# Moving attention's steps by sixteenths of a slot, and reordering the statements within one

**Trace summary.** The page is one execution under the profiler, slowest core; times in us unless marked ns, Lnnn a source line. Parts: engine busy times, 40 slices in busy tenths (PEclk is TensorE's granted clock), DMA queues, the critical chain, the costliest instruction groups (busy, mean ns, idle before and its releaser), DMA issues.

```text
span 1233.0 us, 25541 instructions
## 1 busy us (share of the span) xinstructions
PE 1168.1 (95%) x8905; PEld 879.7 (71%) x8905; DVE 972.6 (79%) x1881; ACT 762.0 (62%) x1507; POOL 497.9 (40%) x375
## 2 busy tenths in 40 slices
PE   8988999999999988999999999999999999999996
PEld 4455556555565655555557899999999999999982
DVE  4678776756657888775767889899888999999976
ACT  3456555555664644455564477787777887777841
POOL 1122212102122111201100148887888778788740
PEclk9999999989999998999999999999999999999999
DMA  9570000000000000003004179999999999999988
GB/s 349 172 302 1 2 18 2 10 9 2 15 10 10 9 1 22 1 10 95 29 14 141 25 225 299 289 302 302 292 295 306 299 297 296 298 301 294 298 231 290
DMA packets 75167, 189.95 MB, mean 154 GB/s; under 512 B 11544, under 2 KB 12184, under 8 KB 74832
## 3 DMA queue, kind: packets, MB, share of 16 engines
q1 hardware_dynamic: 44704, 116.27, 28.0%
q0 software_dynamic: 28672, 71.32, 23.5%
q10 hardware_dynamic: 1712, 1.32, 0.3%
HBM read 136.36 MB, written 52.51 MB: 153 GB/s over the span
## 4 chain that ended last, share of the span: by engine, by line
PE 71%; DVE 13%; DVEq 4%; issue 3%; DMA 3%; ACT 3%; POOL 0%; SPq 0%; POOLq 0%; ACTq 0%
PE ps L1328 22%; PE ps L1367 12%; PE ps L1147 8%; PE ps L1314 5%; PE ps L1177 4%; PE ps L1132 4%; PE ps L1060 4%; PE ps L1092 4%; DVE nmax L1610 3%; PE ps L1117 2%; DMA acc_dram<-y,slots 1%; PE ps L1032 1%; PE ps L1164 1%; DMA wq<-in_wq_t 1%; PE ps L1195 1%
## 5 line engine op out<-in xcount | busy, mean ns | idle before, releaser
L730 POOL DMA_INDIRECT acc_dram<-y,slots x128 | 252.2, 1971 | 74.1 <-issue 47.9
L1610 DVE TENSOR_REDUCE nmax<-ps 128x1 f32<-128x512 f32 (+3 forms) x304 | 191.3, 656 | 95.3 <-PE ps L1096 52.4
L839 ACT ACTIVATE probs<-ps 128x512 f32<-128x512 f32 (+1 forms) x320 | 159.0, 554 | 87.2 <-PE ps L1132 86.3
L681 POOL TENSOR_SCALAR_AFFINE_SELECT probs<-probs 128x512 f32<-128x512 f32 x64 | 44.3, 691 | 376.7 <-ACT probs L839 376.6
L715 POOL DMA_INDIRECT xg<-h_dram,slots x128 | 130.7, 1021 | 84.4 <-DVE slots L1801 40.5
L1092 PE MATMUL ps<-kpad,qpT 128*128 128x512 f32 (+3 forms) x384 | 146.7, 450 | 15.5 <-DVE nmax L1610 13.4
L1328 PE MATMUL ps<-x_hi,e_gu_hi 128*112 128x256 f32 (+1 forms) x768 | 120.1, 278 | 0.0
L1132 PE MATMUL ps<-qT,kT 98*128 98x512 f32 (+1 forms) x320 | 115.1, 437 | 5.0 <-ACT probs L839 4.8
L1328 PE MATMUL ps<-x_hi,e_gu_lo 128*112 128x256 f32 (+1 forms) x768 | 119.6, 278 | 0.0
L1812 DVE TENSOR_TENSOR e_gu_lo<-e_gu,e_gu_hi 128x1408 fp32r<-128x1408 f32 x64 | 103.8, 1622 | 11.0 <-ACT e_gu_hi L960 9.9
L1328 PE MATMUL ps<-x_lo,e_gu_hi 128*112 128x256 f32 (+1 forms) x768 | 109.9, 279 | 0.0
(11 more groups left out here) (238 smaller groups left out, 2375.1 us busy)
## 6 DMA issues: line engine op xcount, KB each, us to landing
e_gu<-in_gate_up SPq DMA_DIRECT2D x64, 704.0 KB, 7.3
e_d<-in_w_down SPq DMA_DIRECT2D x64, 224.0 KB, 4.7
acc_dram<-h SPq DMA_DIRECT2D x2, 4608.0 KB, 26.0
e_d<-in_w_down SPq DMA_DIRECT2D x64, 128.0 KB, 5.4
wmod_b<-in_wmod SPq DMA_DIRECT2D x2, 2048.0 KB, 22.0
xg<-h_dram SPq DMA_DIRECT2D x16, 256.0 KB, 7.0
acc_a<-acc_dram SPq DMA_DIRECT2D x8, 512.0 KB, 10.0
acc_b<-acc_dram SPq DMA_DIRECT2D x8, 512.0 KB, 7.7
```

Of the source, the lines that this page charges most:

```text
L730: pool.indirect_dma_start(out=acc_dram[a], out_offset=bass.IndirectOffsetOnAxis(ap=slots[:, at:at + 1], axis=0), in_=y[e % 2][:, h, :], in ...
L839: act.activation(probs[:, n % PROBS, 2 * pr:2 * pr + 2, off:CW], unit_bank(2 * n + pr)[:, :, off:CW], ACT.Exp).then_inc(s_exp, 1)
L1610: dve.tensor_reduce(nmax[:, 1 if lo else 0, first:first + heads], max_view(n, heads, hi - lo), AX.X, ALU.max, negate=True).then_inc(s_max, 1)
```

**Starting point.**

- Time, median of 3: 1230.19 us (1229.79 to 1232.54)
- Profiled execution, span: 1233.0 us
- PE busy: 1168.1 us (95%)
- DVE busy: 972.6 us (79%)
- ACT busy: 762.0 us (62%)
- POOL busy: 497.9 us (40%)
- DMA, mean: 154 GB/s

**Reference program.**

```python
mod = (silu(c) @ wmod).reshape(2, 6, 1, -1)            # sa, ca, ga, sb, cb, gb
h = layernorm(x) * (1 + ca) + sa
q, k, v = h @ Wq.T, h @ Wk.T, h @ Wv.T                 # 16 heads of q, one of k and v
q, k = rmsnorm(rope(q), w_qn), rmsnorm(rope(k), w_kn)
attn = softmax(where(causal, q @ k.T * scale, min))
x = x + ga * (rmsnorm(attn @ v, w_pre) @ Wo.T)
h = layernorm(x) * (1 + cb) + sb
scores = sigmoid(h @ router.T)                         # top 8 of 64 experts, capacity 256 rows
moe = sum over experts of weight * (silu(buf @ gate) * (buf @ up)) @ down
x = x + gb * (moe + shared_mlp(h))
```

**Modification.** Three things are given otherwise. Where a chunk's steps start (`STEPS_FROM`, from 6 everywhere to 4 for chunk 2) and its divisions (`DIVIDED`) have a table by chunk, and `MOVED` shifts a part of one tile by up to three sixteenths. Some places that hold for all tiles move (`AT`, `CHUNK_AT`, `FIRST_AT` and the like). In the loops of POOL, ACT, PE and DVE the statements of one `m` stand in another order. The second phase is as it was. Since `stack_out` is issued where `stack` is, its entry in `AT` is not read.

```diff
+        STEPS_FROM = [6, 6, 4, 6, 6, 6, 6, 6]
+        STEPS_OVER = [32, 32, 32, 32, 32, 32, 32, 32]
+        DIVIDED = [4, 4, 2, 4, 4, 4, 4, 2]
...
-                start = (CT * q + CT) * H + OFFSET + lag
+                start = (CT * q + CT) * H + STEPS_FROM[q] + lag
...
-                    if start + n * CT * H // (NG * keys(q)) == m:
+                    if start + n * STEPS_OVER[q] // (NG * keys(q)) == m:
...
-        STATS_AT = 10, 4 * H + 4, 8 * H + 4
+        STATS_AT = 11, 4 * H + 3, 8 * H + 3
...
-        COUNT_AT = (NT // 2 + 1) * H + 1, (NT // 2 + 5) * H + 1, route_at(2, 0) + 6, route_at(3, 0) + 6
+        COUNT_AT = (NT // 2 + 1) * H + 2, (NT // 2 + 5) * H + 1, route_at(2, 3) + 6, route_at(3, 0) + 6
...
-        HOT, HOT_LAST = (25, 36, 47, 57), (17, 21, 25, 29)
-        PLACE, PLACE_LAST = (28, 39, 50, 60), (20, 24, 28, 32)
+        HOT, HOT_LAST = (26, 36, 44, 57), (17, 21, 25, 29)
+        PLACE, PLACE_LAST = (28, 39, 50, 61), (20, 23, 28, 33)
...
         AT = {"normalise": -42, "turn_x": -38, "modulate": -37, "project_kv": -28, "project_q": -26,
-              "key_value_out": -27, "query_out": -23, "squares": -22, "rotate": -15, "head_rms": -11, "split": -9,
+              "key_value_out": -27, "query_out": -23, "squares": -22, "rotate": -14, "head_rms": -11, "split": -9,
               "second_high": -8, "pack": -4, "pack_keys": -3, "pack_out": -4, "keys_out": -3, "end_max": 16,
-              "stack": 16, "stack_out": 16}
-        CHUNK_AT = {"gram": 11, "mean_square": 11, "row_rms": 12}
-        FIRST_AT = {"project": 12, "residual": 16, "rstd": 18, "shift": 21, "turn": 23, "rows": 23, "logits": 25,
+              "stack": 16, "stack_out": 14}
+        MOVED = {"normalise": (0, 0, 0, 0, 0, 0, 0, 0, 0, 0, 0, 0, 0, 0, 0, 0),
+                 "turn_x": (-3, 0, 0, 0, 0, 0, 0, 0, 0, 0, 0, 0, 0, 0, 0, 0),
...
+                 "project_kv": (0, -1, 0, 0, 0, 0, 0, 0, 0, 0, 0, 0, 0, 0, 0, 0),
...
+                 "query_out": (-1, 0, 0, 0, 0, 0, 0, 0, 0, 0, 0, 0, 0, 0, 0, 0),
...
+                 "rotate": (0, 1, 0, 0, 0, 0, 0, 0, 0, 0, 0, 0, 0, 0, 0, 0),
+                 "head_rms": (0, 1, 0, 0, 0, 0, 0, 0, 0, 0, 1, 0, 0, 0, 0, 0),
+                 "split": (0, 0, 0, 0, 0, 0, 0, 0, 0, 0, 0, -1, 0, 0, 0, 0),
+                 "second_high": (0, 0, 0, 0, 1, 0, 0, 0, 0, 0, 1, 0, 0, 0, 0, 0),
+                 "pack": (0, 0, 0, 0, 0, 0, 0, 0, 0, 0, 1, 0, 0, 0, 0, 0),
+                 "pack_keys": (0, 0, 0, 0, 0, 0, 0, 0, 0, 0, 1, 0, 0, 2, 0, 1),
+                 "pack_out": (0, 0, 0, 0, 0, 0, 1, 0, 0, 0, 1, 0, 0, 2, 0, 0),
+                 "keys_out": (0, 0, 0, 0, 0, 0, 0, 0, 0, 0, 1, 0, 0, 2, 0, 1),
+                 "end_max": (0, 0, 0, 0, 0, 0, 0, 0, 0, 0, 0, 0, 0, 0, 0, 1),}
+        CHUNK_AT = {"gram": 11, "mean_square": 11, "row_rms": 15}
+        FIRST_AT = {"project": 14, "residual": 16, "rstd": 20, "shift": 21, "turn": 23, "rows": 23, "logits": 25,
                     "out": 25}
-        SECOND_AT = {"project": 26, "residual": 27, "rstd": 29, "shift": 30, "turn": 35, "rows": 35, "logits": 36,
+        SECOND_AT = {"project": 26, "residual": 27, "rstd": 30, "shift": 33, "turn": 35, "rows": 35, "logits": 36,
                      "out": 37}
-        CLOSE_FIRST_AT = {"project": 13, "residual": 18, "rstd": 20, "shift": 22, "turn": 24, "rows": 25,
-                          "logits": 26, "out": 26}
-        CLOSE_SECOND_AT = {"project": 15, "residual": 18, "rstd": 20, "shift": 22, "turn": 25, "rows": 27,
+        CLOSE_FIRST_AT = {"project": 13, "residual": 13, "rstd": 20, "shift": 21, "turn": 24, "rows": 23,
+                          "logits": 25, "out": 25}
+        CLOSE_SECOND_AT = {"project": 17, "residual": 18, "rstd": 20, "shift": 22, "turn": 24, "rows": 25,
                            "logits": 27, "out": 30}
...
-            found = [(*divmod(m - AT[part] - n, H), n) for n in range(steps)]
-            return [(t, n) for t, rest, n in found if rest == 0 and 0 <= t < NT]
+            found = [(t, m - AT[part] - MOVED[part][t] - t * H) for t in range(NT)]
+            return [(t, n) for t, n in found if 0 <= n < steps]
...
-                        if m == (CT * q + CT) * H + OFFSET + H // 2 * (g + 1) + LAG + 2:
+                        if m == (CT * q + CT) * H + STEPS_FROM[q] + STEPS_OVER[q] * (g + 1) // NG + DIVIDED[q]:
```

More of the change, by code:

```diff
@@ L475, in build_program @@
-        FIRST_AT = {"project": 12, "residual": 16, "rstd": 18, "shift": 21, "turn": 23, "rows": 23, "logits": 25,
+              "stack": 16, "stack_out": 14}
+        MOVED = {"normalise": (0, 0, 0, 0, 0, 0, 0, 0, 0, 0, 0, 0, 0, 0, 0, 0),
+                 "turn_x": (-3, 0, 0, 0, 0, 0, 0, 0, 0, 0, 0, 0, 0, 0, 0, 0),
+                 "modulate": (0, 0, 0, 0, 0, 0, 0, 0, 0, 0, 0, 0, 0, 0, 0, 0),
+                 "project_kv": (0, -1, 0, 0, 0, 0, 0, 0, 0, 0, 0, 0, 0, 0, 0, 0),
+                 "project_q": (0, 0, 0, 0, 0, 0, 0, 0, 0, 0, 0, 0, 0, 0, 0, 0),
+                 "key_value_out": (0, 0, 0, 0, 0, 0, 0, 0, 0, 0, 0, 0, 0, 0, 0, 0),
+                 "query_out": (-1, 0, 0, 0, 0, 0, 0, 0, 0, 0, 0, 0, 0, 0, 0, 0),
+                 "squares": (0, 0, 0, 0, 0, 0, 0, 0, 0, 0, 0, 0, 0, 0, 0, 0),
+                 "rotate": (0, 1, 0, 0, 0, 0, 0, 0, 0, 0, 0, 0, 0, 0, 0, 0),
[7 more added lines that the diff above has]
+                 "end_max": (0, 0, 0, 0, 0, 0, 0, 0, 0, 0, 0, 0, 0, 0, 0, 1),}
@@ L688, in _ @@
             for m in range(FIRST * H, END):
+                for q in chunk_due(m, "row_rms"):
+                    row_rms(q)
+                for k, at in enumerate(STATS_AT, 2):
+                    if m == at + STATS[k][1] - STATS[k][0] + 1:
+                        tiles_rstd(k)
+                for tile, _ in tile_due(m, "rstd"):
+                    tile_rstd(tile)
                 for q, g, kt in steps_at(m):
@@ L691, in _ @@
                         causal(q, g, kt)
[L692 to L695, removed]
                 for tile, _ in due(m, "head_rms"):
                     head_rms(tile)
-                for k, at in enumerate(STATS_AT, 2):
-                    if m == at + STATS[k][1] - STATS[k][0] + 1:
-                        tiles_rstd(k)
             row_rms(CLOSE)
@@ L896, in _ @@
                     exponentials(q, g, kt)
+                for t, n in stack_due(m):
+                    stack_out(t, n)
                 for q, g, kt in steps_at(m, LAG):
@@ L899, in _ @@
                         copy_out(q, g)
-                for t, n in stack_due(m):
-                    stack_out(t, n)
                 for t, _ in due(m, "key_value_out"):
                     key_value_out(t)
+                for t, _ in tile_due(m, "rows"):
+                    rows_T(t)
                 for t, _ in due(m, "query_out"):
                     query_out(t)
+                if m == route_at(3, ROUTED - 1):
+                    store_weights(3)
                 for t, _ in due(m, "squares"):
@@ L909, in _ @@
                     normalise(t)
+                for t, _ in due(m, "modulate"):
+                    modulate(t)
+                for t, _ in tile_due(m, "out"):
+                    logits_out(t)
                 for t, _ in due(m, "second_high"):
                     second_high(t)
-                for t, _ in due(m, "modulate"):
-                    modulate(t)
+                if m == (NT + 1) * H:
+                    shared_up_hi()
                 for t, _ in due(m, "pack_out"):
@@ L917, in _ @@
                     keys_out(t)
[L918 to L921, removed]
                 for t in range(3 * RT):
@@ L925, in _ @@
                             weigh(t, half)
-                if m == (NT + 1) * H:
-                    shared_up_hi()
                 for b in range(B):
@@ L930, in _ @@
                         shared_down_hi(b)
-                if m == route_at(3, ROUTED - 1):
-                    store_weights(3)
             def rows_hi(n, p):
@@ L1262, in _ @@
             for m in range(FIRST * H, END):
-                t, h = divmod(m, H)
                 if m == H:
                     pe.wait_ge(s_late, 80)
+                t, h = divmod(m, H)
                 if 0 <= t < NT:
@@ L1274, in _ @@
                     modulation_rows(MOD_AT.index(m))
-                for tile, n in stack_due(m):
-                    stack(tile, n)
+                for tile, _ in due(m, "turn_x"):
+                    if tile:
+                        turn_x(tile)
                 for tile, n in due(m, "project_kv", 2):
@@ L1279, in _ @@
                     project_kv(tile, 2 * n + 1)
+                for tile, n in stack_due(m):
+                    stack(tile, n)
                 for tile, n in due(m, "project_q", KC):
                     project_q(tile, n)
-                for tile, _ in due(m, "turn_x"):
-                    if tile:
-                        turn_x(tile)
                 for tile, _ in due(m, "pack"):
                     pack(tile)
+                for q in chunk_due(m, "gram"):
+                    gram(q)
```

(21 more changed lines are left out.)

**Forecast.** PE was taken to bound attention, with 42.87 us idle. Some 9 us of four waits go and collisions give back 3 to 4, leaving 5 to 6 off 1230.19: 1225 us, range 1216 to 1234.

**Effect.** Run time went down by 1.0%.

The changed kernel takes 1219.03 us, the median of four runs (1216.97 to 1219.76). The kernel before stands beside it with 1231.37, and the ratio is 0.9899 with a 95% interval of 0.9884 to 0.9913. By the two medians it is 12.3 us faster, but that difference needs a caution: the 1231.37 is the median of four executions of which one, left out of the ratio, took 2864.72 us; the other three have a median of 1230.19, 11.2 us above the changed kernel. The profiled execution has a span of 1217.4 us.

The account below looks back on a forecast made before the run.

Parts of the forecast that it names:

- The bound: Attention half, 50 to 650 us: PE bounds it; at most its 42.87 us idle plus the clock's 3% can be won.
- A third of the four named waits: PE in attention: of waits for row maximum's bank, stacked queries' copy, exponentials and maximum's parts (27.4 us), some 9 us goes.
- Which statements do it: DVE's statistics and split last in a sixteenth change the row maximum's wait; ACT's stack copy ahead of copy_out shortens 5.1 us.
- the later mask: Strongest way to lose: queries' copy or mask later, 14 tiles each lose up to 0.5 us, about 1237 us; slower 0.22.
- later shift and projection: A chunk's tail: later rstd, shift and output projection lengthen slack that PE waited for (oT and oms, 2.7 us together).
- The give-back of 3 to 4 us: Attention: new collisions from the moved statements cost 3 to 4 us of the some 9 won.
- new collision: Chunk 2's steps start two sixteenths sooner, behind the last stack; one of the collisions that together give back 3 to 4 us.
- The clock: PE in 50 to 650 us: mean granted clock 0.97; its 3% could be won besides idle time, with no size given.

**Why the forecast had the side right and the size too small.**

The forecast was 1225 us, 5 to 6 off, with a range of 1216 to 1234; the kernel took 1219.0, some 12 off (12.3 by the medians). The side was right and the range held, but the gain was more than twice the one forecast.

**The main cause.** It is where the statements of a chunk's tail stand. With only the tail's places changed the kernel takes 1221.9 us beside 1230.8, 8.9 of the 12.3 us. In attention PE, which computes the scores for the row maximum in three banks, and DVE, which reduces and frees them, wait for each other: DVE for PE 85.2 us in 580, PE for DVE 13.4. Two places in the tail stood in the way of that.

The first is shown. The second norm's shift (two DVE instructions, 0.74 and 0.75 us) stood right ahead of reductions that PE waited for, and PE stood still for 1.52 us behind it, at 180.64 and again at 490.24 us. With only the second tile's places changed both waits are gone, the two slots are 1.5 and 1.3 us shorter, and the kernel takes 1227.4 us beside 1231.4.

The second is shown in size only. The first tile's output projection (two halves of 1.88 us on PE) stood two sixteenths sooner; with that one number moved from 12 to 14 the kernel takes 1227.4 us, and PE's waits in the trace fall by 3.9 us. Why they fall is argued and not shown: at the projection from 378 us DVE still waits for 4.0 us where it was 4.4, and the two slots there are 1.0 us shorter together. With the tile's rstd moved as well it takes 1225.6 us, and the two intervals overlap.

**The bound, right.** The forecast held that only attention changes and that PE bounds it with 42.9 us of idle time. Attention's last exponential ends 14.1 us sooner in the trace, and the expert phase behind it, in which nothing was changed, keeps the lead and adds 1.5 us. PE's idle time is 35.5 us.

**A third of the four named waits, right in sum and by other means.** The four (row maximum's bank, copy of the stacked queries, exponentials, parts of the maximum) summed to 27.4 us and the forecast gave 9 away. Measured: 7.9 + 5.8 + 1.9 + 2.0 = 17.6 us, so 9.8 went. But they did not go by the statements that the forecast named, so that the sum agrees is in part luck.

**Which statements do it, wrong.** The forecast credited the orders: DVE's statistics and split standing last, and ACT's stack copy ahead of the copy of the output. With the new orders and the old places the kernel takes 1232.5 us beside 1230.9, ratio 1.0009 (0.9997 to 1.0022), and the new places with the old orders take 1218.0. The wait for the stack's copy, which was to shrink from 5.1 us, is 5.5 with the orders alone and 5.8 with everything. In the trace of the orders alone the row maximum's waits are 1.5 us less, and those for the causal mask 2.2 us more; the forecast had named the later mask as a way to lose, and in this trace it is one. It did say of the later shift and projection that they lengthen slack, and put 2.7 us on it, for the waits by their own names. Their cost stood mostly under another name: PE's wait for the row maximum, 13.4 us and the largest of all.

**The give-back of 3 to 4 us, too large.** PE's other waits from 40 to 640 us went from 13.1 to 15.2 us, so 2.1 came back. Chunk 2's earlier start, named as a new collision, is none: alone it takes 1228.8 us beside 1230.9, 0.28% off, and taken out of the changed kernel it leaves 1218.3. It removes one wait of 1.81 us for the exponentials, and with it a stretch of 3.4 to 6.8 us at half speed that all ten profiled kernels with the old start have right behind this wait.

**The clock, named and not priced.** This is the largest single part of the missing size: the forecast wrote "plus what the clock's 3% is worth" and gave it no term. Over 70 executions of the kernel before, PE's granted clock averaged 0.9867, which is 32.6 us at half speed in the span (31.5 to 35.3 by round); over four of the changed kernel 0.9898, or 24.9 us. A stretch with the same 253 matmuls and the same waits took 2.6 us longer for 6.8 us at half speed, 0.38 for each; another took 0.8 longer for 3.4; and over the 178 executions of all kernels, each against its own kernel's mean, one us of half speed goes with 0.26 us of time. So the 7.7 us fewer are worth 2 to 3 us. The Trainium skill, on the page "TensorE: Matmul & The Clock Gate" (Terms), puts the penalty at about the half-speed time times one half, which makes an estimate of 3.9 us here. The two stretches measured 0.38 and 0.24 in place of 0.5, so in both the Trainium skill's figure lies above the measured one.

The sum as it should have been: PE's waits fell from 40.5 to 32.8 us, 7.7 off, and the clock 2 to 3, so 10 to 11 of 12.3 us. The rest, 1 to 2 us, is not accounted for, and the waits are those of one execution each. Four things stay open: what makes the clock fall in general, since in one profile it fell behind waits of 0.5 us and in another not behind the same; whether the lower idle time causes the higher clock, which the runs show side by side and at the one wait of 1.81 us together; how much of the first tile's 5.8 us is rstd's move; and what the tiles' own places are for, which alone cost 0.14% (0.01 to 0.27) and leave no mark with the rest.

**What to carry to other kernels.**

In a pipeline placed by hand, look for the short operation of a side chain that stands just ahead of what frees the other engine's buffer: its cost appears in full under the buffer's name (here 1.5 us of norm under the row maximum), not under its own. A move of one number can then be worth more than a new order of everything: one place gave 4.0 us, the orders of four engines none. An order that measures as nothing can still be a gain and a loss of the same size, which only the waits tell. Where an engine is 93% busy at a mean clock of 0.97, price both: its idle time, and in this kernel about 0.25 to 0.4 us for each us at half speed.

**What the runs showed of the hardware.**

The same kernel's executions differ by the clock's share: of the kernel before, the four at a mean granted clock of 0.990 took 1228.4 us (median) and the 23 at 0.985 or 0.986 took 1232.7. So a difference of 2 us between two single profiles can be the clock alone. Slots without half-speed time repeat within 0.1 us: between the stacks of tiles 1 and 2 the kernel before and nine variants that leave the tiles' own places alone all take 19.2 us.

The clock also fell without any long pause. In the kernel before it fell at 155.1 us; PE's longest wait in the 20 us ahead of that was 0.87 us, and from 151.9 to 190.6 us PE was busy for 35.1 of 38.7 us. One such place repeats: the clock fell behind the one wait of 1.81 us for the exponentials in ten traces of ten, and not there in the four traces that lack the wait.
